# Gram products and squares of the spectral weights ahead of the second sample's first convolution; the first sample's waves ahead of the second's columns

## The chip, the cores and the metric

One Trainium2 chip, all 8 of its cores. The batch of 16 images is cut into 8 pairs, and each core runs the same program on its own two samples, with no exchange between cores. The metric is the device time in microseconds (us) of the slowest core.

## The reference

```python
def reference(x, ...):                                  # x: 16 x 32 x 96 x 96
    x = x + L0(_gn(x))                                  # _gn: every channel to mean 0, variance 1
    return x + L1(_gn(x))

def L0(x):                                              # convolutions with kernels of each sample
    gate = softmax(x.mean(axis=(-2, -1)) @ gate_w.T + gate_b)
    kw1 = einsum('be,eoihw->boihw', gate, experts_w1) + conv1_w      # 32 x 32 x 3 x 3, kw2 alike
    kb1 = gate @ experts_b1 + conv1_b                                # kb2 alike
    out1 = relu(conv3x3_same(x, kw1, kb1))
    return x + conv3x3_same(out1, kw2, kb2)

def L1(x):                                              # low modes of a Fourier transform
    X = einsum('bcnm,in,jm->bcij', x, Px_f, Pt_f)       # 33 x 33 modes kept
    out = einsum('bcij,coij->boij', X, wr + 1j * wi)    # one 32 x 32 matrix for each mode
    return real(einsum('boij,in,jm->bonm', out, Px_i, Pt_i))
```

## The kernel before

A sample lies in the chip's memory as 128 partitions (4 interleaved rows by 32 channels) times 24 row groups times 96 columns. Both samples s = 0, 1 of a core go through these stages. In the names below, name(k, s) is chunk k of sample s.

1. Statistics, gate, blended kernels, then `conv1(k, s)` and `conv2(k, s)`, five chunks each, on TensorE (PE). Every number is split into a high and a low half-precision part, so that a chunk is 9 pairs of matmuls (lines 1088 and 1089). ScalarE (ACT) reads the result of conv1 twice (`relu`, lines 477 and 479), GpSimd (POOL) makes the low part (line 378), VectorE (DVE) copies both into the layout that conv2 wants (`copy_ob`, lines 807 and 808).
2. The residual. Of sample 0 DVE does all five chunks (`add_residual`, line 815); of sample 1 ACT copies four from PSUM (`conv_copy`, line 486) and POOL adds them, and DVE does the fifth. DVE then takes the second normalisation's statistics (`x2_stats` line 824, `x2_gather` lines 828 and 680). PE sums them over partitions (`stats2(s)`, line 1117), and DVE works out scale and offset in ten short steps (`x2_norm(s)`, lines 833 to 836), after which the normalised image is written.
3. The forward transform of a sample is a chain of PE products, each read by ACT (high part) and then by DVE (low part): `transposes(k, s)` with six chunks (line 1132; `t_high` 503, `t_low` 850), `columns(k, s)` with three chunks (line 1153; `y_high` 511, `y_low` 857), `rows_high`, `rows_low` (line 1186; `p_high` 518, `p_low` 863), `complex_waves(s, 0)` and `(s, 1)` (line 1210), whose result ACT and DVE write, with signs, as eight pieces for each sample (`u_out`, lines 538 and 872).
4. `mixing()`: one small matrix for each mode, both samples in one product. Groups of modes are `bank_products(a, v)` (line 1219), the last row of modes is `last_row_products` (line 1231).
5. The scale of the mixed modes comes from the root mean square of the spectral weights. Most of the sum of squares is the trace of `gram`, 80 products of a 128 x 128 block of the weights with itself into one PSUM area (`gram_products`, line 1181); the rest comes from seven `squares(n)` of ACT (line 532). `mixed_norm` (DVE, line 878) reads the trace, a matmul with ones (line 1245) adds up over partitions, and `mixed_scale` (DVE, lines 885, 668 to 675 and 888 to 891) makes the scale `dsc` and `mask_sc`.
6. ACT and DVE pick the modes out of PSUM with that scale: `d_start(a)` (559), `last_row_high` (548, 551), `last_row_low` (900), `d_select(a)` (914), `d_low(a)` (927). Then the way back: `rows_back` (1272), `columns_back` (1294), `final`, and the stores.

The order of each engine's work is the order in which the program is written. An engine takes its instructions strictly in that order and waits on semaphores, so that whatever stands behind a waiting instruction waits too. In the kernel before, the 80 gram products are spread in eight pieces between the products of the forward transforms of both samples:

```python
            conv2(4, 1)
            gram_products(0, 32)
            stats2(1)
            gram_products(32, 34)
            columns(0, 0)
```

`stats2(1)` waits for the spread statistics of sample 1 (`st2_rhs`). `columns(0, 0)` waits for all six `t_low` of sample 0, and `t_low(5, 0)` stands on DVE between `x2_gather(1)` and `x2_norm(1)`. `u_out` of both engines waits for all squares, since the squares are written into the space of `u`.

## Time and profile before

| | us |
|---|---|
| median of 3 runs (142.82 to 145.97) | 144.57 |
| the profiled execution, its own time | 145.48 |
| its span on the slowest core (core 3); the other cores 140.3 to 143.2 | 143.7 |
| PE busy, 1590 matmuls | 97.0 (68%) |
| DVE busy, 297 instructions | 115.2 (80%) |
| ACT busy, 129 instructions | 78.4 (55%) |
| POOL busy, 59 instructions | 46.8 (33%) |
| chain that ended last: DVE 49%, PE 30%, issue 7%, DMA 6%, ACT 4% | |

The span runs from the first to the last instruction of the slowest core; 1.8 us of the profiled time lie around it. Busy shares are means over stages with different limits. The chain that ended last is followed back from the last instruction, at each step to what released it.

### The profile page before, as it was taken

What the parts mean: (1) busy time and instruction counts of PE and PEld (TensorE: products, weight loads), DVE (VectorE), ACT (ScalarE), POOL (GpSimd) and SP (SyncE); (2) the same over time, 40 slices, a digit from 0 to 9 for tenths busy, and PEclk for the clock granted to TensorE, in tenths of its full rate; (3) what the DMA queues carried; (4) which work ended last, traced back from release to release, by engine and by line L of the source; (5) the groups of instructions that cost most, each with busy time, mean ns of one, the idle gap of its engine ahead of it and who ended that gap; (6) DMA issues with size and microseconds to landing.
All of it is one profiled execution on the core that took longest, in us unless ns stands there. A gap on an engine that the chain in (4) does not pass through costs nothing.

```text
span 143.7 us, 3870 instructions; the slowest of 8 cores (140.3 to 143.7 us)
## 1 busy us (share of the span) xinstructions
PE 97.0 (68%) x1590; PEld 65.6 (46%) x1590; DVE 115.2 (80%) x297; ACT 78.4 (55%) x129; POOL 46.8 (33%) x59
## 2 busy tenths in 40 slices
PE   0001719499809993069854999999998895499810
PEld 0001203245505551036432456799987891488710
DVE  3346999999998499999999995899779669659570
ACT  4000997038633399206955587999896193144510
POOL 4000499006640099910853334515400000000540
PEclk9999999999985799658999599999999999789995
DMA  4999999999994000000039493088490000000786
GB/s 133 211 292 275 350 329 342 325 342 322 319 338 179 0 0 0 0 0 0 7 64 191 78 243 90 0 161 172 111 227 5 0 5 5 0 5 20 223 247 178
DMA packets 11649, 20.78 MB, mean 145 GB/s; under 512 B 6832, under 2 KB 9264, under 8 KB 10416
## 3 DMA queue, kind: packets, MB, share of 16 engines
q1 hardware_dynamic: 11632, 20.54, 50.2%
q8 instruction: 12, 0.20, 0.6%
q14 instruction: 5, 0.04, 0.1%
HBM read 15.82 MB, written 4.72 MB: 143 GB/s over the span
## 4 chain that ended last, share of the span: by engine, by line
DVE 49%; PE 30%; issue 7%; DMA 6%; ACT 4%; SPq 1%; DVEq 0%
PE bank L1088 10%; DMA xin<-in_x 6%; PE bank L1272 5%; DVE w2n L783 4%; PE bank L1132 4%; DVE room L718 4%; DVE kwacc L776 4%; PE bank L1153 3%; PE bank L1294 3%; DVE bst L688 3%; DVE w1n L783 3%; DVE bst L824 2%; DVE xin L815 2%; DVE u L872 2%; DVE norm L914 2%
## 5 line engine op out<-in xcount | busy, mean ns | idle before, releaser
L1088 PE MATMUL bank<-room,w1s 128*64 128x480 f16 x90 | 22.9, 419 | 11.2 <-DVE xin L815 9.3
L1088 PE MATMUL bank<-room,w2n 128*64 128x480 f16 (+1 forms) x90 | 23.1, 416 | 4.6 <-DVE room L808 4.6
L1089 PE MATMUL bank<-room,w2s 128*64 128x480 f16 (+1 forms) x90 | 23.2, 417 | 0.0
L1089 PE MATMUL bank<-room,w1n 128*64 128x480 f16 (+1 forms) x90 | 22.2, 411 | 0.0
L1088 PEld LDWEIGHTS bank<-room,w1s 128*64 128x64 f16 x90 | 10.8, 124 | 21.2 <-DVE w1s L786 10.4
L378 POOL TENSOR_TENSOR room<-room 128x480 f16<-128x480 f32 (+3 forms) x16 | 12.4, 774 | 21.9 <-ACT room L479 21.2
L477 ACT ACTIVATE room<-bank,kb,wsc 128x480 f32<-128x480 f32 (+2 forms) x12 | 7.9, 679 | 17.9 <-PE bank L1089 17.9
L1088 PEld LDWEIGHTS bank<-room,w2n 128*64 128x64 f16 x90 | 10.6, 124 | 14.5 <-issue 9.8
L444 ACT ACTIVATE norm<-xin,nrm 128x576 f32<-128x576 f32 (+1 forms) x6 | 6.1, 1020 | 16.4 <-DVE nrm L700 16.4
L434 POOL TENSOR_TENSOR room<-t_hl,room 96x384 f32<-96x384 f32 x4 | 3.4, 861 | 32.4 <-ACT t_hl L578 32.4
L357 POOL TENSOR_TENSOR room<-norm,room 128x576 f16<-128x576 f32 (+1 forms) x5 | 7.4, 1478 | 14.7 <-ACT room L451 14.4
L1089 PEld LDWEIGHTS bank<-room,w1n 128*64 128x64 f16 x90 | 10.8, 124 | 0.4
L1089 PEld LDWEIGHTS bank<-room,w2s 128*64 128x64 f16 x90 | 10.6, 124 | 0.0
L688 DVE BATCH_NORM_STATS2 bst<-xin 128x6 f32<-128x384 f32 x12 | 5.9, 549 | 5.6 <-DMA xin<-in_x 5.6
L1272 PE MATMUL bank<-tab,norm 128*32 128x192 f16 x192 | 7.6, 280 | 3.8 <-issue 3.8
L479 ACT ACTIVATE room<-bank,kb,wsc 128x480 f16<-128x480 f32 (+3 forms) x16 | 9.5, 604 | 0.1
L850 DVE TENSOR_TENSOR t_hl<-bank,t_hl 96x512 f16<-96x512 f32 x12 | 7.7, 678 | 1.6 <-ACT t_hl L503 1.4
L1113 PE MATMUL bank<-slots,cst 128*128 128x12 f32 x4 | 1.0, 316 | 11.7 <-DVE slots L680 11.7
L1219 PE MATMUL bank<-corn,u 128*32 128x128 f32 x272 | 8.2, 274 | 0.5 <-DVE u L872 0.5
L532 ACT ACTIVATE u<-corn 128x640 f32<-128x640 f32 (+3 forms) x7 | 8.3, 1191 | 0.0
L931 DVE SCALAR_TENSOR_TENSOR room<-bank,room 128x384 f16<-128x384 f32 x8 | 4.4, 552 | 4.1 <-ACT room L571 4.1
L1219 PEld LDWEIGHTS bank<-corn,u 128*32 128x32 f32 x272 | 7.3, 110 | 0.8 <-issue 0.7
(151 smaller groups left out, 258.2 us busy)
## 6 DMA issues: line engine op xcount, KB each, us to landing
corn<-in_corners SPq DMA_DIRECT2D x6, 1088.0 KB, 20.4
corn<-in_corners SPq DMA_DIRECT2D x2, 1360.0 KB, 31.9
xin<-in_x SPq DMA_DIRECT2D x6, 384.0 KB, 9.3
x_scratch<-xin SPq DMA_DIRECT2D x8, 288.0 KB, 5.1
room<-x_scratch SPq DMA_DIRECT2D x2, 1152.0 KB, 7.7
out<-room SPq DMA_DIRECT2D x2, 576.0 KB, 4.4
out<-room SPq DMA_DIRECT2D x4, 288.0 KB, 3.9
wx<-in_weights SPq DMA_DIRECT2D x2, 384.0 KB, 8.8
```

The lines of the kernel that those rows point to most:

```text
L357: nc.gpsimd.tensor_tensor(g_b[:, 1, a:b, 1:W + 1], norm[:, a:b], g_b[:, 0, a:b, 1:W + 1], ALU.subtract).then_inc(gl_pool, 1)
L378: nc.gpsimd.tensor_tensor(dst[p0:p1, 1, a:b, 1:W + 1], o32[p0:p1, k, g0:g0 + b - a], dst[p0:p1, 0, a:b, 1:W + 1], ALU.subtract).then_inc(o ...
L477: nc.scalar.activation(o32[0:p1, k, g0:g1], ps[0:p1, g0:g1], ACT.Relu, bias=kb[0:p1, s, 0:1], scale=ps_sc[0:p1, 0:1])
L479: ins = nc.scalar.activation(dst[p0:p1, 0, a:b, 1:W + 1], ps[p0:p1, g0:g0 + b - a], ACT.Relu, bias=kb[p0:p1, s, 0:1], scale=ps_sc[p0:p1, 0:1])
L532: nc.scalar.activation(u_room[:, room:room + b - a], corn_flat[:, a:b], ACT.Square, accum_out=square_sums[:, n:n + 1]).then_inc(squares_do ...
L688: ins = nc.vector.bn_stats(bst[:, k, :], flat[:, 384 * k:384 * k + 384])
L783: ins = nc.vector.tensor_copy(wn[C * q + C:C * q + 2 * C, t, :, C:M], wn[C * q:C * q + C, t, :, 0:C])
L850: nc.vector.tensor_tensor(t_v[1][:, :, cols], t_banks[s][k][0:W, :].rearrange("p (n c) -> p c n", c=C), t_v[0][:, :, cols], ALU.subtract). ...
L1088: nc.tensor.matmul(ps[0:64, 0:ng[0] * W], left[:, wp, d, :], lo[:, gp, a:a + ng[0], d:d + W], **edge)
L1089: ins = nc.tensor.matmul(ps[64:128, 0:ng[1] * W], right[:, wp, d, :], hi[:, gp, a:a + ng[1], d:d + W], **edge)
L1219: ins = nc.tensor.matmul(mix_ps[a][C * k:C * k + C, at:at + P], u[:, v, l, KR * k:KR * k + KR].rearrange("p k q -> p (k q)"), corn[:, v, K ...
L1272: ins = nc.tensor.matmul(zr_ps[k % 3][at:at + LP, S * H * o:S * H * (o + 1)], waves[:, 2 * (2 * k + o) + q], rhs[:, part], start=(n == 0 a ...
```

## The change

On PE, all 80 gram products run in one piece between `conv2` of sample 0 and `conv1` of sample 1; their wait for `nrm2_done` becomes one for `gate_max`. The sum of squares over partitions (`square_total`) stands between `transposes(4, 0)` and `transposes(5, 0)`. `stats2(1)` comes behind `columns(0, 0)` and `columns(1, 0)`, `rows_high(0)` between the transposes of sample 1, and both `complex_waves` of sample 0 stand around `columns(0, 1)`. On ACT, four squares come ahead of `relu(0, 1)`, two between the relus and one ahead of `normalise2(0)`. On DVE, `mixed_norm` moves behind `copy_ob(4, 1)` and `mixed_scale` behind `t_low(4, 0)`. On ACT and DVE the `u_out` of sample 0 are put between the `y_high` and `y_low` of sample 1. The sums of sample 0's second statistics go to another part of the PSUM bank, since the gram matrix now occupies their old place, and the squares are written further back in `u`.

```diff
-        st2_ps = [small_ps[:, 32:32 + R * 3], bank[4][:, 0:R * 3]]
+        st2_ps = [small_ps[:, 3 * P:3 * P + R * 3], bank[4][:, 0:R * 3]]
...
-                act.wait_ge(blended, 2 * S - 1)
-                room = SQ_COLS * (n % SQ_ROOMS)
+                room = EB * DX * C + SQ_COLS * (n % SQ_ROOMS)
...
# ScalarE
+            for n in range(4):
+                squares(n)
             for k in range(3):
                 relu(k, 1)
-            squares(0)
+            squares(4)
             relu(3, 1)
-            squares(1)
+            squares(5)
             relu(4, 1)
             conv_copy(0)
+            squares(6)
             for a in range(0, G, XG):
                 normalise2(0, (a, a + XG))
...
             p_high(0)
-            squares(6)
-            for k in range(YCH):
-                y_high(k, 1)
+            y_high(0, 1)
             u_out(0, U_PARTS[0:2])
+            y_high(1, 1)
+            u_out(0, U_PARTS[2:4])
+            y_high(2, 1)
             p_high(1)
-            u_out(0, U_PARTS[2:4])
             u_out(1, U_PARTS[0:2])
...
# VectorE
             copy_ob(4, 1)
+            mixed_norm()
             x2_stats(0, 1)
...
             t_low(4, 0)
+            mixed_scale()
             x2_stats(3, 1)
             add_residual(4, 1)
...
             p_low(0)
-            for k in range(YCH):
-                y_low(k, 1)
-            u_out(0, U_PARTS[0:1])
+            y_low(0, 1)
+            u_out(0, U_PARTS[0:2])
+            y_low(1, 1)
+            u_out(0, U_PARTS[2:4])
+            y_low(2, 1)
             p_low(1)
-            u_out(0, U_PARTS[1:2])
             u_out(1, U_PARTS[0:2])
-            u_out(0, U_PARTS[2:4])
             u_out(1, U_PARTS[2:4])
-            mixed_norm()
-            mixed_scale()
...
# TensorE
+            gram_products(0, n_gram)
             for k in range(NCH):
                 conv1(k, 1)
...
             transposes(4, 0)
+            square_total()
             transposes(5, 0)
             conv2(4, 1)
-            gram_products(0, 32)
-            stats2(1)
-            gram_products(32, 34)
             columns(0, 0)
             columns(1, 0)
+            stats2(1)
             columns(2, 0)
             for k in range(3):
                 transposes(k, 1)
-            gram_products(34, 42)
+            rows_high(0)
             for k in range(3, TCH):
                 transposes(k, 1)
-            rows_high(0)
             rows_low(0)
-            gram_products(42, 47)
-            columns(0, 1, between=lambda: complex_waves(0, 0))
+            complex_waves(0, 0)
+            columns(0, 1)
+            complex_waves(0, 1)
             columns(1, 1)
             columns(2, 1)
-            complex_waves(0, 1)
             rows_high(1)
-            gram_products(47, 49)
             rows_low(1)
-            gram_products(49, 58)
             complex_waves(1, 0)
-            gram_products(58, 61)
             complex_waves(1, 1)
-            gram_products(61, n_gram)
             mixing()
```

Line numbers of the changed kernel are two lower on DVE (the lines of `mixed_scale` and what stands behind it too), one lower on ACT behind line 528, and on PE two lower up to line 1181.

VectorE between `t_low(4, 0)` and the fifth residual of sample 1. Before (L850 is `t_low(4, 0)`, L824 `x2_stats`, L815 `add_residual(4, 1)`, L828 and L680 `x2_gather(1)`):

```order
L850 TENSOR_TENSOR t_hl<-bank,t_hl 96x32x16
L824 BN_STATS bst<-xin 128x6
L815 SCALAR_TENSOR_TENSOR xin<-bank,wsc,xin 128x384
L824 BN_STATS bst<-xin 128x6
L828 BN_AGGR stat<-bst 128x2
L680 TENSOR_TENSOR slots<-cst,stat 128x12
```

The same place now (L848 is `t_low(4, 0)`, L883 to L889 `mixed_scale`):

```order
L848 TENSOR_TENSOR t_hl<-bank,t_hl 96x32x16
L883 TENSOR_REDUCE dsc<-bank 128x1
L666 TENSOR_SCALAR rtmp<-dsc 128x1
...
L888 TENSOR_SCALAR mask_sc<-cst,dsc 128x4
L889 RECIPROCAL dsc<-dsc 128x1
L822 BN_STATS bst<-xin 128x6
L813 SCALAR_TENSOR_TENSOR xin<-bank,wsc,xin 128x384
```

The twelve instructions of `mixed_scale` stand ahead of the statistics and the residual that complete sample 1.

TensorE from the end of `conv2(4, 1)`. Before (L1181 gram, L1117 `stats2(1)`, L1153 columns, L1132 transposes of sample 1, L1186 rows):

```order
L1181 MATMUL bank<-corn 128x128 x30
L1117 MATMUL bank<-slots,cst 128x12
L1181 MATMUL bank<-corn 128x128 x2
L1153 MATMUL bank<-tab,t_hl 128x34 x96
L1132 MATMUL bank<-cst,norm 96x128 x12
L1181 MATMUL bank<-corn 128x128 x8
L1132 MATMUL bank<-cst,norm 96x128 x12
L1186 MATMUL bank<-tab,y_hl 128x34 x27
L1181 MATMUL bank<-corn 128x128 x5
L1153 MATMUL bank<-tab,t_hl 128x34 x22
L1210 MATMUL bank<-p_hl,tab 128x153 x8
```

The same place now (L1151 columns, L1115 `stats2(1)`, L1130 transposes, L1189 rows, L1213 complex waves):

```order
L1151 MATMUL bank<-tab,t_hl 128x34 x66
L1115 MATMUL bank<-slots,cst 128x12
L1151 MATMUL bank<-tab,t_hl 128x34 x30
L1130 MATMUL bank<-cst,norm 96x128 x12
L1189 MATMUL bank<-tab,y_hl 128x34 x18
L1130 MATMUL bank<-cst,norm 96x128 x12
L1189 MATMUL bank<-tab,y_hl 128x34 x9
L1213 MATMUL bank<-p_hl,tab 128x153 x8
L1151 MATMUL bank<-tab,t_hl 128x34 x33
L1213 MATMUL bank<-p_hl,tab 128x153 x8
```

`stats2(1)` has moved behind 66 column products, the gram products are gone from between, and both complex waves of sample 0 stand ahead of `columns(1, 1)`.

ScalarE in the waves. Before (L518 `p_high`, L511 `y_high(k, 1)`, L532 squares, L538 `u_out`):

```order
L518 ACTIVATE p_hl<-bank 128x306
L532 ACTIVATE u,square_sums<-corn 128x1408
L511 ACTIVATE y_hl<-bank 96x34x11 x2
L511 ACTIVATE y_hl<-bank 96x34x10
L538 ACTIVATE u<-bank,cst 128x2x9x17 x2
L518 ACTIVATE p_hl<-bank 128x306
L538 ACTIVATE u<-bank,cst 128x2x9x17 x6
```

The same place now (L537 `u_out`):

```order
L518 ACTIVATE p_hl<-bank 128x306
L511 ACTIVATE y_hl<-bank 96x34x11
L537 ACTIVATE u<-bank,cst 128x2x9x17 x2
L511 ACTIVATE y_hl<-bank 96x34x11
L537 ACTIVATE u<-bank,cst 128x2x9x17 x2
L511 ACTIVATE y_hl<-bank 96x34x10
L518 ACTIVATE p_hl<-bank 128x306
L537 ACTIVATE u<-bank,cst 128x2x9x17 x4
```

Four of the six `u_out` that stood behind `p_high(1)` remain there, and four now stand between the `y_high` of sample 1.

## Rows read from the trace of the kernel before

**Rows 1.** Cores view: span and granted TensorE clock

```profile
core 3: 143.7 us, clock 0.918
```

**Rows 2.** Chain that ended last, core 3: start, us, what

```profile
94.65 2.56 PE bank L1153 x96
97.22 1.34 PE bank L1132 x12
```

**Rows 3.** Timeline of DVE, core 3: start, us, engine, line, operation [idle before]

```profile
90.66 0.69 DVE L850 TENSOR_TENSOR t_hl<-bank,t_hl 96x512 f16<-96x512 f32 x1
...
92.17 0.62 DVE L815 SCALAR_TENSOR_TENSOR xin<-bank,wsc,xin 128x384 f32<-128x384 f32 x1 [0.22 <-PE bank L1089]
...
93.74 0.17 DVE L680 TENSOR_TENSOR slots<-cst,stat 128x12 f32<-128x12 f32 x1
93.83 0.68 DVE L850 TENSOR_TENSOR t_hl<-bank,t_hl 96x512 f16<-96x512 f32 x1
94.43 0.20 DVE L833 BATCH_NORM_AGGREGATE mv<-bank 128x2 f32<-128x12 f32 x1
...
96.39 0.87 DVE L844 TENSOR_SCALAR norm<-xin,nrm 128x384 f32<-128x384 f32 x2
...
111.50 0.28 DVE L878 SCALAR_TENSOR_TENSOR unread_gram<-bank,cst 128x128 f32<-128x128 f32 x1
...
112.27 0.17 DVE L885 TENSOR_REDUCE dsc<-bank 128x1 f32<-128x8 f32 x1 [0.48 <-PE bank L1245]
```

**Rows 4.** Timeline of ACT, core 3

```profile
81.23 2.87 ACT L496 ACTIVATE norm<-xin,nrm 128x768 f32<-128x768 f32 x3
...
97.81 3.23 ACT L503 CAST t_hl<-bank 96x512 f16<-96x512 f32 x6
...
101.35 1.37 ACT L532 ACTIVATE u<-corn 128x1408 f32<-128x1408 f32 x1
...
102.74 0.48 ACT L511 ACTIVATE y_hl<-bank 96x374 f16<-96x374 f32 x1
...
106.22 3.98 ACT L538 ACTIVATE u<-bank,cst 128x306 f32<-128x306 f32 x6
114.45 0.37 ACT L559 ACTIVATE norm<-bank,mask_sc 128x128 f32<-128x128 f32 x1 [4.25 <-DVE mask_sc L890]
114.72 2.33 ACT L548 ACTIVATE wx<-bank,dsc 8x160 f16<-8x160 f32 x4
```

**Rows 5.** Timeline of PE, core 3

```profile
62.22 0.58 PE L1088 MATMUL bank<-room,w1s 128*64 128x480 f16 x1 [7.22 <-DVE xin L815]
62.59 0.61 PE L1088 MATMUL bank<-room,w1s 128*64 128x480 f16 x1
...
66.12 0.37 PE L1088 MATMUL bank<-room,w1s 128*64 128x480 f16 x1
66.32 0.37 PE L1088 MATMUL bank<-room,w1s 128*64 128x480 f16 x1
...
91.98 2.21 PE L1181 MATMUL bank<-corn 128*128 128x128 bf16 x32
...
101.14 0.70 PE L1153 MATMUL bank<-tab,t_hl 96*128 96x34 f16 x22
...
109.44 1.95 PE L1219 MATMUL bank<-corn,u 128*32 128x128 f32 x64 [0.52 <-DVE u L872]
...
113.06 0.79 PE L1231 MATMUL bank<-corn,u 128*8 128x32 f32 x67
...
124.20 0.83 PE L1272 MATMUL bank<-tab,norm 128*32 128x192 f16 x16 [3.79 <-issue]
```

**Rows 6.** Timeline of PE, core 0, start of `rows_back`

```profile
123.15 0.51 PE L1272 MATMUL bank<-tab,norm 128*32 128x192 f16 x16 [2.12 <-issue]
```

**Rows 7.** Windows, core 3: us, PE, PEld, DVE, ACT, POOL busy (count), clock, DMA, GB/s

```profile
66.00:68.00 2.00, 2.00 (x24) 1.22 (x22) 1.95 (x6) 1.96 (x4) 0.00 (x0) 1.00 0.00 0
124.00:126.00 2.00, 1.80 (x48) 1.83 (x52) 0.75 (x4) 0.28 (x1) 0.00 (x0) 0.50 0.00 0
```

More of the change, by code:

```diff
@@ L617, in _ @@
             conv_copy(2)
-            squares(2)
             conv_copy(3)
@@ L621, in _ @@
             t_high(5, 0)
-            squares(3)
-            squares(4)
-            squares(5)
             y_high(0, 0)
@@ L1174, in gram_products @@
                         pe.wait_ge(corner_ld[k], 32)
-                    pe.wait_ge(nrm2_done, 1)
+                    pe.wait_ge(gate_max, S)
                 for k in range(a, b):
@@ L1183, in gram_products, with square_total @@
                     ins.then_inc(gram_ps, 1)
+            def square_total():
+                pe.wait_ge(sq_rhs, 1)
+                pe.wait_ge(squares_done, len(SQUARES) - 1)
+                nc.tensor.matmul(sq_ps, const("ones"), square_sums[:], start=True, stop=True).then_inc(sq_sum, 1)
             def row_product(s, j, t, w):
@@ L1242, in mixing @@
                 bank_products(1, 0)
-                pe.wait_ge(sq_rhs, 1)
-                pe.wait_ge(squares_done, len(SQUARES) - 1)
-                nc.tensor.matmul(sq_ps, const("ones"), square_sums[:], start=True, stop=True).then_inc(sq_sum, 1)
                 pe.wait_ge(u_scalar, 4)
-                pe.wait_ge(u_vector, 5)
+                pe.wait_ge(u_vector, 4)
                 bank_products(0, 1)
```

## Prediction

> **What bounds the kernel now.** First the cores view: the slowest core is core 3 with 143.7 us at a mean clock of 0.918 [rows 1]; all durations below are this core's. Then the chain that ended last: in the stretch that the change touches it goes through the end of sample 1's convolution, the columns of sample 0 and the transposes of sample 1 from 97.22 us on [rows 2]. The timelines tell what stands behind that. DVE takes the fifth residual of sample 1 at 92.17, 0.22 us after PE gives it, has its statistics spread at 93.91, reads the sums back at 94.43, and writes the normalised image from 96.39 [rows 3]. This stretch is a relay between DVE and PE with almost no slack. At the end of the waves the mixing starts on PE at 109.44 [rows 5]. ACT then has to wait 4.25 us, until 114.45, for `mask_sc` [rows 4], since DVE takes `mixed_norm` only at 111.50, behind its last `u_out`, and `mixed_scale` at 112.27 [rows 3]. So the scale stands on the path at the end, and PE's gram products don't, or hardly.
>
> **The change, part by part, on core 3.**
>
> *Gram products.* 32 of them take 2.21 us, 0.069 us each, at full clock [rows 5]; 80 take 5.5 us. They go into PE's idle 7.22 us ahead of 62.22, where PE waits for DVE's residual of sample 0 [rows 5]. They start at 55.0 and end at 60.5, so I cost them at nothing. Without this cover they would cost 5.5. The idle time left is about 2 us, and conv1 of sample 1 should start at the full clock. In before it starts at half: pairs 0.37 us apart at 62.22, 0.20 at 66.12 [rows 5], some 8 pairs, so PE would be 1.6 us earlier. I credit none of it: DVE is busy 1.95 of 2 us there [rows 7], hands out the next residuals in its own order, and sets the pace.
>
> *Squares on ACT.* Four lie in ACT's idle time ahead of the first relu of sample 1. The seventh (1408 elements, 1.37 us, with its accumulator read about 1.5 [rows 4]) stands ahead of `normalise2(0)`, whose three parts began at 81.23 [rows 4]. The first transposes then start some 0.4 us later, and `t_high(0, 0)`, behind all three parts, 1.6 us later. `transposes(2, 0)` needs `t_low(0, 0)`. I carry +0.6 us up to `t_low(4, 0)`, which ended at 91.3 [rows 3] and now ends at 91.9. The bounds are 0 and 1.5.
>
> *`mixed_scale` in DVE's relay.* From 112.27 to the start of its reader at 114.45 it takes 2.2 us [rows 3, 4]. Its input is there in time, so it doesn't wait, but it stands ahead of the last `x2_stats` of POOL's chunks (0.6 us) and the fifth residual. The residual starts at 91.9 + 2.2 + 0.6 = 94.7 instead of 92.17 [rows 3]. From there to the spread statistics it was 93.91 - 92.17 = 1.74 us: 96.5. **Term A: +2.6.**
>
> *`stats2(1)` behind two column chunks.* These wait for `t_low(5, 0)` (0.6 us), 97.1. The 96 column products took 2.56 us [rows 2], so 66 take 1.76: 98.9. Reading back the sums took 0.4 us from the start of `stats2(1)` and the scale 1.96 (94.43 to 96.39) [rows 3]: the image is written from 101.25. The first half of the 0.87 us [rows 3] releases the first transposes at 101.7. In before they started at 97.22 [rows 2]. That is 4.5 us in all. **Term B: +1.9** beyond A. What queues behind the late image: ACT's and POOL's parts, all transposes, both halves of the forward transform of sample 1.
>
> *The waves.* In before, 12.2 us go from 97.22 to the mixing at 109.44 [rows 2, 5]. Now: six `t_high` at 0.54 us (3.23 for six [rows 4]) end about 4.1 after the first transposes, `p_high(0)` at +4.5, `complex_waves(0, 0)` at +5.1. Only then come `columns(0, 1)`, which in before started at 101.14, +3.9 [rows 5]. The chunk ends at +6.0, and its `y_high`, two `u_out` (0.66 each, 3.98 for six [rows 4]), `y_high` (0.48 [rows 4]), two `u_out` and the last `y_high` follow on ACT. DVE does the same with its own. The last `y_high` comes 1 us later than PE could allow, `y_low` behind it at +10.4. Then rows, `p_high(1)`, two complex waves, and one more `u_out`: the mixing starts at +13.7. The 46 gram products that filled PE between these have gone, but ACT and DVE set the pace. **Term C: +1.5.**
>
> *The scale, gone from the end.* `last_row_high` started at 114.72 [rows 4]. It now waits for the last row's products only. They ended at 113.06 + 0.79 = 113.85, 4.4 us after the mixing began [rows 5], of which 0.8 was the wait for the sum of squares, which has gone: 3.7 with the start. Before it was 114.72 - 109.44 = 5.3. **Term D: -1.5.** The other pickings stand behind it in the same order, with nothing else to gain: PE's last bank was no part of the chain.
>
> *The clock.* With the gram products gone, PE idles from about 93.1 to 97.1, 4 us. After 7.22 us of idle time the matmuls ran at half clock [rows 5], after 3.79 too: 16 products in 0.83 us at 124.20, and the window's clock is 0.50 [rows 5, 7]. After 2.12 on core 0 they took 0.51, the full clock [rows 6]. So I expect the two column chunks at half. There is no column product at half clock in this trace. The nearest rows are those of `rows_back`: 1.6 times longer [rows 5, 6], which would be 1.1 us more; the bounds are 0 and twice, 1.8 us. **Term E: +0.9.** The Trainium skill (TensorE: Matmul & The Clock Gate, "Wait — 56ns, not 53.3ns?") gives N ÷ 1.2 GHz as the spacing of cold matmuls, which for 34 columns is an estimate of 28 ns against the 27 of rows 2. By that rule E would be 0.1 and the sum 4.6; no row here shows a cold product so narrow.
>
> Sum: 2.6 + 1.9 + 1.5 - 1.5 + 0.9 = **+5.4 us**. On the profiled execution's 145.5 this is 150.9; that execution lies 0.9 over the median of 144.57, and from the median it is **150.0 us**, 3.7% longer. About 2% is what a measurement of this kernel can tell from no change: 2.9 us.
>
> **Rivals.**
>
> 1. *The clock stays low through the waves.* If the columns don't bring it back, PE's transposes take twice their time, about 1 us a chunk against ACT's 0.54 [rows 4], and PE sets the pace: +2 us, and the mixing's first banks (1.95 us for 64 products [rows 5]) another 1: 153. For: PE's work is thinner without the gram fill. Against: in the first convolution 3.4 us of work brought it back. 20%.
> 2. *The full clock in the convolutions gives time back.* The same 8 slow pairs stand again between 79.4 and 82.8. If the gram products keep the clock up there too, PE reaches the transposes 1.6 us sooner; with E at its lower end: 147.5. Against: that drop comes 20 us after the gram block, and the seventh square makes the transposes wait for ACT. 13%.
> 3. *Not slower.* The same mechanism also in conv1, where DVE would have to follow PE: 3.3 us given back of 4.5: 145.8. It decides only from where DVE idles ahead of the residuals, which rows 7 speak against. 7%.
> 4. *Only the end counts.* DVE's relay had slack that the trace hides, terms A and B vanish, the tail gives 1.5 and C is half: about 144; with the whole 4.25 us wait of ACT gained it is 141. Against: 0.22 us of idle time ahead of the residual. 4%.
>
> The forecast itself: 56%, 148.5 to 151.5.
>
> **How the numbers follow.** The range takes in rivals 1 and 2: 147.0 to 153.0. Faster by 2% (under 141.7) only in the far end of rival 4: 3%. Within 2% (to 147.5): rest of 4, rival 3 and a third of 2: 12%. Slower: 85%.
>
> **What would show it.** In the changed profile: the gram products between 55 and 61 with no idle time behind them above 2.5 us; `mixed_scale` on DVE ahead of the fifth residual, and this residual 2.5 us later against the first transposes of sample 0; PE idle about 4 us ahead of the columns, with a clock of 0.5 in them (term E); `stats2(1)` 1.8 to 3.5 us behind `t_low(5, 0)`; 13 to 14 us from the first transposes of sample 1 to the mixing; no wait of ACT for `mask_sc`. The prediction is wrong if the residual isn't late, or if the convolutions end more than 1.5 us sooner than before.

## The result, and the profile after

| | before | after |
|---|---|---|
| median of 4 runs on one chip, us | 144.16 (142.82 to 145.97) | 154.78 (154.20 to 154.82) |
| after / before, 95% interval | | 1.074 [1.069, 1.078] |

The changed kernel is 7.4% slower. The forecast was slower, but 150.0 us, and 154.8 lies outside its range of 147 to 153. The direction was right, the size was half of what came.

The cores view of the changed kernel: its slowest core, with span and mean granted clock, against 0.918 in [rows 1].

```profile
core 6: 153.0 us, clock 0.869
```

The page's sums for core 6 and its slices of PE and of the granted clock:

```profile
PE 102.9 (67%) x1590; PEld 71.2 (46%) x1590; DVE 115.4 (75%) x297; ACT 78.9 (52%) x129; POOL 46.9 (31%) x59
...
PE   0003645999099995895589991759845999199920
...
PEclk9999999999857999599977999556975599969996
...
DVE 46%; PE 29%; issue 9%; ACT 6%; DMA 5%; SPq 1%; DVEq 0%; ACTq 0%
```

DVE, ACT and POOL do the same work in nearly the same time as before. PE is busy 5.9 us longer with the same 1590 matmuls, so these ran slower on the whole, and the clock line shows two dips that before does not have: one between 96 and 107 us and a second between 113 and 123. The dips ahead of 84 us stand in before too.

The timeline of PE on core 6 through the changed stretch: start, us, engine, line, operation, count [idle before]. It answers to [rows 5].

```profile
54.36 4.96 PE L1179 MATMUL bank<-corn 128*128 128x128 bf16 x80
...
96.53 2.03 PE L1151 MATMUL bank<-tab,t_hl 96*128 96x34 f16 x66 [4.27 <-DVE t_hl L848]
98.40 0.58 PE L1115 MATMUL bank<-slots,cst 128*128 128x12 f32 x2
...
101.53 2.80 PE L1130 MATMUL bank<-cst,norm 128*96 128x128 f32 x12 [1.68 <-DVE norm L842]
...
107.84 0.73 PE L1213 MATMUL bank<-p_hl,tab 128*128 128x153 f16 x8 [0.83 <-ACT p_hl L518]
...
113.08 1.12 PE L1189 MATMUL bank<-tab,y_hl 96*128 96x34 f16 x27 [1.54 <-ACT y_hl L511]
114.73 2.23 PE L1213 MATMUL bank<-p_hl,tab 128*128 128x153 f16 x16 [0.52 <-ACT p_hl L518]
118.55 4.99 PE L1222 MATMUL bank<-corn,u 128*32 128x128 f32 x96 [1.59 <-DVE u L870]
123.36 0.80 PE L1234 MATMUL bank<-corn,u 128*8 128x32 f32 x67
```

The timeline of DVE on core 6, against [rows 3]:

```profile
90.71 0.69 DVE L848 TENSOR_TENSOR t_hl<-bank,t_hl 96x512 f16<-96x512 f32 x1 [0.19 <-ACT t_hl L503]
91.32 0.15 DVE L883 TENSOR_REDUCE dsc<-bank 128x1 f32<-128x8 f32 x1
...
94.06 0.60 DVE L813 SCALAR_TENSOR_TENSOR xin<-bank,wsc,xin 128x384 f32<-128x384 f32 x1
...
95.62 0.17 DVE L678 TENSOR_TENSOR slots<-cst,stat 128x12 f32<-128x12 f32 x1
...
99.02 0.21 DVE L831 BATCH_NORM_AGGREGATE mv<-bank 128x2 f32<-128x12 f32 x1 [2.63 <-PE bank L1115]
...
100.99 0.87 DVE L842 TENSOR_SCALAR norm<-xin,nrm 128x384 f32<-128x384 f32 x2
```

And the timeline of ACT on core 6, where the last row's modes are picked, against [rows 4]:

```profile
116.55 2.51 ACT L537 ACTIVATE u<-bank,cst 128x306 f32<-128x306 f32 x4 [1.87 <-PE bank L1213]
123.67 0.37 ACT L558 ACTIVATE norm<-bank,mask_sc 128x128 f32<-128x128 f32 x1 [4.61 <-PE bank L1222]
```

`mixed_scale` (from L883) now stands ahead of the fifth residual. The readback of sample 1's sums (L831) waits 2.63 us for `stats2(1)`. ACT's wait of 4.25 us for `mask_sc` has gone from the end, and a wait of 4.61 us for PE's mixing products stands in its place. So the engine that was ahead at the end is now the one that is waited for.

The windows of core 6, columns as in [rows 7], show the clock under these rows:

```profile
60.00:62.00 2.00, 0.31 (x2) 0.22 (x4) 1.87 (x7) 1.27 (x2) 1.05 (x2) 0.90 0.01 4
62.00:64.00 2.00, 2.00 (x12) 1.02 (x10) 1.91 (x6) 0.00 (x0) 0.00 (x0) 0.50 0.00 0
...
96.00:98.00 2.00, 1.47 (x52) 1.50 (x53) 0.39 (x1) 0.34 (x1) 0.00 (x0) 0.50 0.92 172
...
104.00:106.00 2.00, 2.00 (x27) 1.88 (x26) 1.38 (x2) 0.90 (x3) 0.00 (x0) 0.51 0.81 190
...
110.00:112.00 2.00, 1.54 (x62) 1.44 (x58) 2.00 (x4) 2.00 (x5) 0.00 (x0) 1.00 0.03 8
112.00:114.00 2.00, 0.92 (x26) 0.82 (x27) 1.72 (x4) 1.03 (x3) 0.00 (x0) 0.70 0.00 0
114.00:116.00 2.00, 1.48 (x19) 1.38 (x16) 0.48 (x1) 0.43 (x1) 0.00 (x0) 0.50 0.00 0
...
120.00:122.00 2.00, 2.00 (x48) 2.00 (x43) 0.00 (x0) 0.00 (x0) 0.00 (x0) 0.50 0.04 8
124.00:126.00 2.00, 2.00 (x92) 2.00 (x82) 1.05 (x3) 1.75 (x4) 0.00 (x0) 1.00 0.03 8
```

The clock is at half from 96 to about 106, is back at full by 110, and falls again at 113, where PE idles 1.54 us behind the last columns. It comes back only within the mixing, which has by then run 96 products in 4.99 us. In before, the first 64 took 1.95 [rows 5].

The times of one core hide how steady this is over the cores. For all kernels of this study the same seven moments were read from the timelines of all 8 cores, each counted from the start of the core's own last product of `conv2(4, 0)`, and the median over the cores was taken:

| kernel | transposes(0,0) | 5th residual | image | mixing | last_row_high | rows_back | end |
|---|---|---|---|---|---|---|---|
| before | 28.66 | 37.39 | 41.61 | 54.69 | 59.99 | 69.47 | 88.31 |
| after | 29.09 | 39.95 | 46.88 | 64.42 | 70.03 | 79.55 | 98.84 |
| a1_scale_late | 29.12 | 38.28 | 45.15 | 63.27 | 69.12 | 78.64 | 98.25 |
| a2_stats_first | 29.01 | 39.88 | 44.27 | 61.00 | 66.59 | 76.11 | 95.46 |
| a3_fill | 29.00 | 39.92 | 46.43 | 62.01 | 65.93 | 75.44 | 94.56 |
| b1_gram_early | 29.12 | 38.13 | 42.35 | 56.03 | 61.71 | 71.18 | 90.89 |
| b2_gram_early_dummy | 29.13 | 38.14 | 42.36 | 57.80 | 62.96 | 72.43 | 92.91 |
| a4_waves_old | 29.09 | 39.95 | 46.88 | 61.00 | 65.24 | 74.76 | 94.44 |
| a7_fill_waves | 29.02 | 39.88 | 46.80 | 63.36 | 66.91 | 76.44 | 94.50 |
| b4_scale_early | 29.08 | 39.94 | 44.14 | 59.95 | 64.44 | 73.93 | 94.84 |
| a5_both | 29.10 | 38.27 | 42.49 | 59.09 | 64.09 | 73.59 | 92.78 |
| a9_stats_waves | 29.11 | 39.97 | 44.36 | 58.20 | 63.27 | 72.78 | 92.62 |
| c2_gap_fill | 28.79 | 38.30 | 42.52 | 55.37 | 60.56 | 70.07 | 89.30 |
| c3_gap | 28.83 | 38.20 | 42.43 | 57.03 | 61.18 | 70.69 | 89.98 |

"Image" is the start of DVE's two writes of sample 1's normalised image, "mixing" PE's first mixing product. The 10.5 us between the first two rows come as: 2.56 to the fifth residual, 2.71 from there to the image, 4.46 from the image to the mixing, 0.31 up to `last_row_high`, 0.04 up to `rows_back` and 0.45 behind it. Behind `rows_back` all these kernels run the same code, and it took from 18.06 to 20.91 us; so less than 1 us in the last column says little, and the columns ahead of it say more. The profile of c2_gap_fill alone is of an execution counted to the chip's slower state (145.44 us, 1.6% above the fastest of its kernel), though neither die lags in it (142.1 and 141.9 us).

### The profile page after: what moved, and what is told of

Its sections match the earlier page's. It is cut to its first block, busy times and chain, and to the rows that moved or that the text cites. A ratio compares the mean times of both kernels' runs of the same rounds, so it can differ in the third digit from the quotient of the medians.

```text
span 153.0 us, 3865 instructions; the slowest of 8 cores (149.7 to 153.0 us)
## 1 busy us (share of the span) xinstructions
PE 102.9 (67%) x1590; PEld 71.2 (46%) x1590; DVE 115.4 (75%) x297; ACT 78.9 (52%) x129; POOL 46.9 (31%) x59
## 4 chain that ended last, share of the span: by engine, by line
DVE 46%; PE 29%; issue 9%; ACT 6%; DMA 5%; SPq 1%; DVEq 0%; ACTq 0%
PE bank L1086 7%; DMA sml<-in_small 5%; PE bank L1272 5%; PE bank L1130 4%; DVE w2n L781 4%; DVE room L716 4%; DVE kwacc L774 3%; PE bank L1222 3%; PE bank L1294 2%; DVE w1n L781 2%; DVE bst L822 2%; DVE xin L813 2%; DVE room L805 2%; PE bank L1213 2%; DVE norm L912 2%
## 5 line engine op out<-in xcount | busy, mean ns | idle before, releaser
L378 POOL TENSOR_TENSOR room<-room 128x480 f16<-128x480 f32 (+3 forms) x16 | 12.4, 778 | 21.8 <-ACT room L479 21.0
L477 ACT ACTIVATE room<-bank,kb,wsc 128x480 f32<-128x480 f32 (+2 forms) x12 | 8.0, 680 | 12.5 <-PE bank L1087 12.4
L1222 PE MATMUL bank<-corn,u 128*32 128x128 f32 x272 | 10.1, 319 | 1.6 <-DVE u L870 1.6
L1222 PEld LDWEIGHTS bank<-corn,u 128*32 128x32 f32 x272 | 9.5, 131 | 2.0 <-issue 1.9
L848 DVE TENSOR_TENSOR t_hl<-bank,t_hl 96x512 f16<-96x512 f32 x12 | 8.0, 683 | 2.8 <-ACT t_hl L503 2.7
L1130 PE MATMUL bank<-cst,norm 128*96 128x128 f32 x48 | 8.5, 331 | 2.0 <-DVE norm L842 1.7
L912 DVE SCALAR_TENSOR_TENSOR norm<-bank,mask_sc,norm 128x128 f32<-128x128 f32 (+2 forms) x15 | 5.1, 341 | 4.9 <-ACT norm L558 4.6
L1151 PE MATMUL bank<-tab,t_hl 96*128 96x34 f16 x192 | 5.8, 184 | 4.3 <-DVE t_hl L848 4.3
```

Source lines behind the costliest of these rows:

```text
L378: nc.gpsimd.tensor_tensor(dst[p0:p1, 1, a:b, 1:W + 1], o32[p0:p1, k, g0:g0 + b - a], dst[p0:p1, 0, a:b, 1:W + 1], ALU.subtract).then_inc(o ...
L477: nc.scalar.activation(o32[0:p1, k, g0:g1], ps[0:p1, g0:g1], ACT.Relu, bias=kb[0:p1, s, 0:1], scale=ps_sc[0:p1, 0:1])
L848: nc.vector.tensor_tensor(t_v[1][:, :, cols], t_banks[s][k][0:W, :].rearrange("p (n c) -> p c n", c=C), t_v[0][:, :, cols], ALU.subtract). ...
L912: ins = nc.vector.scalar_tensor_tensor(out=sel, in0=ps[:, k], scalar=mask_sc[:, k:k + 1], in1=sel, op0=ALU.mult, op1=ALU.add)
L1130: ins = nc.tensor.transpose(t_banks[s][k][0:W, P * q:P * q + P], norm[:, TG * k + q, :], const("ident"))
L1222: ins = nc.tensor.matmul(mix_ps[a][C * k:C * k + C, at:at + P], u[:, v, l, KR * k:KR * k + KR].rearrange("p k q -> p (k q)"), corn[:, v, K ...
```

## The experiments

The theory after the result: three changes of order (scale in DVE's relay, `stats2(1)` behind the columns, the waves) cost about what was forecast, and the loss of the gram products from the gaps between PE's other work costs the rest through the clock. The rival: the clock matters only in the columns, and the waves are slow because of their order.

**Undo one part of the relay.** First `mixed_scale` on DVE, put back behind the waves:

```diff
             t_low(4, 0)
-            mixed_scale()
             x2_stats(3, 1)
...
             u_out(1, U_PARTS[2:4])
+            mixed_scale()
```

> The changed kernel (154.8 us) with mixed_scale back on DVE behind the last u_out, nothing else undone. Theory order (each misplaced step costs its own length): DVE reaches the fifth residual 2.2 us sooner, and pays about 0.8 for the scale ahead of d_start again because the mixing's first banks hide part of it: 152.5 to 153.5. Theory clock (the half clock of TensorE is the larger part, and it comes from TensorE's 4.3 us of idle time ahead of the columns): the idle time falls to about 2.1 us, the clock stays up in the columns and the transposes of sample 1, and the gain is 2.2 plus about 2 to 3: 149.5 to 151.

Measured: ratio to before 1.065 [1.058, 1.073]. The residual came 1.67 us sooner (38.28), the image 1.73, the mixing 1.15, the end 0.59. The step takes the time that it was charged with, but most of the gain is lost further on. Both dips of the clock are still there, and the timeline of PE on core 0 has all of it:

```profile
93.73 1.95 PE L1151 MATMUL bank<-tab,t_hl 96*128 96x34 f16 x66 [2.61 <-DVE t_hl L848]
...
98.65 2.80 PE L1130 MATMUL bank<-cst,norm 128*96 128x128 f32 x12 [1.68 <-DVE norm L842]
...
112.45 2.23 PE L1213 MATMUL bank<-p_hl,tab 128*128 128x153 f16 x16 [0.52 <-ACT p_hl L518]
116.28 5.35 PE L1222 MATMUL bank<-corn,u 128*32 128x128 f32 x96 [1.59 <-DVE u L870]
```

The 96 mixing products took 5.35 us on this core and 4.99 on core 6 of the changed kernel, and from the image to the mixing it was 18.12 us instead of 17.54: a stretch that starts sooner doesn't win if the clock comes back no sooner. The clock theory missed too, in the form in which it was put there: the idle time ahead of the columns fell from 4.27 to 2.61 us on every core, and the clock still fell on all of them.

Then `stats2(1)` on PE, ahead of the columns again:

```diff
             conv2(4, 1)
+            stats2(1)
             columns(0, 0)
             columns(1, 0)
-            stats2(1)
             columns(2, 0)
```

> The changed kernel with stats2(1) ahead of columns(0, 0) again. Both theories: the image of sample 1 is ready 2.3 us sooner, of which 1.9 count (term B), since the columns of sample 0 must run in any case; the clock is at half from before the columns on. About 152.5; 154 or more would mean that the place of stats2(1) costs nothing.

Measured: 1.046 [1.036, 1.056]. From the residual to the image it was 4.39 us instead of 6.93, so the order alone costs 2.54; 4.22 had been there in before. The mixing and the end came 3.4 us sooner, 1.1 more than the 2.3 expected. In core 0's timeline the second twelve transposes run at full speed (1.50 us, against 2.12 on core 6 of the changed kernel). This is the dearest line of the relay.

Both together:

> The changed kernel with mixed_scale at the end of DVE's waves again and stats2(1) ahead of columns(0, 0) again. What differs from the kernel with early gram products (image 42.3, mixing 56.0 us after the end of sample 0's conv2) is the order of the waves alone. Theory order at full clock: 1.6 us more from the image to the mixing. Theory clock: the new order opens idle time on TensorE, the clock falls for the complex waves and the mixing too, and it is 3 to 3.5 more up to the mixing and another 1.5 in its first banks: 149.5 to 151 on a chip where before takes 144.5.

Measured: 1.027 [1.017, 1.038]; the image at 42.49, the end at 92.78, 6.1 us sooner than in the changed kernel. With `stats2(1)` in front, the late scale is worth 2.7 us at the end (95.46 to 92.78), while it was worth 0.6 behind the columns. The two are not additive. The clock in the waves stays low here too, although the relay is as fast as in b1_gram_early below.

**Give PE something to do in the gaps.** a3_fill is the changed kernel with 40 products of a constant by itself (`warm`, 512 columns, L1075), into PSUM areas that nobody reads at that time; nothing is taken away. They stand where PE idles: 16 behind the last convolution, 6 ahead of the transposes, the others in the waves.

```diff
             conv2(4, 1)
+            pe.wait_ge(c2_copy, 1)
+            warm(16, bank[0])
             columns(0, 0)
...
             columns(2, 0)
+            warm(6, bank[0])
             for k in range(3):
...
             rows_low(0)
+            warm(4, fw[0])
             complex_waves(0, 0)
...
             columns(2, 1)
+            warm(6, bank[0])
             rows_high(1)
             rows_low(1)
+            warm(2, fw[1])
             complex_waves(1, 0)
             complex_waves(1, 1)
+            warm(6, fw[1])
             mixing()
```

> The changed kernel with 40 matmuls of 512 columns that compute nothing needed, in TensorE's idle gaps: 16 ahead of columns(0, 0), 6 ahead of the transposes of sample 1, 4 ahead of complex_waves(0, 0), 6 ahead of rows_high(1), 2 behind rows_low(1), 6 ahead of the mixing. Theory clock: granted clock 1.0 from 92 to 130 us and 4 to 5 us less: 150. Theory order: the clock is 1.0 but the time stays within 1 us of 154.8, as ACT and DVE set the pace.

Measured: 1.044 [1.036, 1.051], 4.3 us sooner at the end, with the order of the changed kernel untouched. The timeline of PE on core 1:

```profile
91.25 3.63 PE L1075 MATMUL bank<-cst 128*128 128x512 f16 x16
95.60 1.81 PE L1151 MATMUL bank<-tab,t_hl 96*128 96x34 f16 x66 [0.72 <-DVE t_hl L848]
97.26 0.37 PE L1115 MATMUL bank<-slots,cst 128*128 128x12 f32 x2
...
98.27 2.73 PE L1075 MATMUL bank<-cst 128*128 128x512 f16 x6
100.78 1.77 PE L1130 MATMUL bank<-cst,norm 128*96 128x128 f32 x12
...
102.84 1.49 PE L1130 MATMUL bank<-cst,norm 128*96 128x128 f32 x12
...
112.39 1.29 PE L1213 MATMUL bank<-p_hl,tab 128*128 128x153 f16 x16
...
115.30 2.83 PE L1222 MATMUL bank<-corn,u 128*32 128x128 f32 x96 [0.32 <-DVE u L870]
```

The same 16 wave products take 1.29 us and not 2.23, the same 96 mixing products 2.83 and not 4.99. So the second dip is one of the clock, and it goes when the gaps are filled, on all 8 cores. The first dip went on cores 0, 2, 4 and 5 and moved to about 97 to 102 us on the other four. This is what PE's windows on core 1 show (us, PE busy, clock, DMA share, GB/s):

```profile
96.00:98.00 2.00, 2.00 (x80) 0.99 0.91 174
98.00:100.00 2.00, 2.00 (x21) 0.50 0.95 208
100.00:102.00 2.00, 2.00 (x12) 0.66 0.46 94
```

PE was busy all of the time from 98 to 100 us, and the clock was at half. The 6 fillers took 2.73 us in it and pushed the transposes back. On core 0, with the same fillers and a gap of 0.73 us ahead of the columns, the same time looks like this:

```profile
98.00:100.00 2.00, 1.51 (x12) 1.00 0.85 165
```

a7_fill_waves keeps only the last three of these pieces (6, 2 and 6 products):

> The changed kernel with fill on TensorE only from rows_high(1) on: 6 matmuls of 512 columns ahead of rows_high(1), 2 behind rows_low(1), 6 ahead of the mixing. It tells the two half-clock stretches apart. Theory clock: the second stretch (113 to 123 us) goes away, worth 1.0 in the complex waves and 2.0 in the mixing's first 96 products: 151.5 to 152. If the first stretch is the one that matters: over 153.5.

Measured: 1.021 [1.006, 1.036] against before on another chip, where before itself took 146.9 to 148.5 us, so that the table is the better comparison. The waves gain 1.1 us up to the mixing and 2.1 more up to `last_row_high` (3.55 us from the mixing on, against 5.61). 14 fillers in three gaps give back 3.1 us by `rows_back`, with the clock at 1.00 in the mixing on all 8 cores. The rival falls with this run.

**The order of the waves.** The changed kernel with the order of before on PE, ACT and DVE between the transposes of sample 1 and the mixing:

```diff
-            rows_high(0)
             for k in range(3, TCH):
                 transposes(k, 1)
+            rows_high(0)
             rows_low(0)
-            complex_waves(0, 0)
-            columns(0, 1)
-            complex_waves(0, 1)
+            columns(0, 1, between=lambda: complex_waves(0, 0))
             columns(1, 1)
             columns(2, 1)
+            complex_waves(0, 1)
```

with `y_high`, `y_low` and `u_out` of ACT and DVE as in before.

> The changed kernel (154.8 us) with the waves in the order of before on PE, ACT and DVE (rows_high(0) behind all transposes, complex_waves(0, 0) inside columns(0, 1), complex_waves(0, 1) behind columns(2, 1), u_out of sample 0 behind the y_high and y_low). Theory order: the new order costs the 2.6 us that the run with full clock showed from the image to the mixing, so 152 to 152.5. Theory clock alone: no gain, 154 to 155.

Measured: 1.016 [1.002, 1.031] on the second chip. From the image to the mixing 14.12 us instead of 17.54, and 4.24 instead of 5.61 to `last_row_high`. The old order is worth 4.4 us at the end, 3 times the +1.5 that was forecast for the new one. The timeline of PE on core 0:

```profile
109.83 1.29 PE L1212 MATMUL bank<-p_hl,tab 128*128 128x153 f16 x16 [0.60 <-ACT p_hl L518]
112.71 1.96 PE L1221 MATMUL bank<-corn,u 128*32 128x128 f32 x64 [1.59 <-DVE u L869]
```

and on core 7:

```profile
112.96 4.50 PE L1221 MATMUL bank<-corn,u 128*32 128x128 f32 x96 [1.59 <-DVE u L869]
```

The old order leaves PE no gap behind the columns, and the waves of sample 1 run at full clock. The gap of 1.59 us ahead of the mixing stays on every core, but only core 7 runs the mixing slowly behind it; on the other seven the first 96 products run at a clock of 1.00. So the two causes hang together: the new order makes more gaps, and with them the clock goes, on all 8 cores of the changed kernel and on one here.

The old waves with `stats2(1)` in front as well:

> The changed kernel with stats2(1) first again and the waves in the order of before; what is left of the change is the early gram products and squares and mixed_scale in DVE's relay. Against the kernel with early gram products alone (+1.4% over before): term A costs 1.8 us at the fifth residual (39.9 against 38.1 us), the scale gone from the end gives back 1.3 to 1.5 with full clock, nothing at half clock. Theory order: within 0.6 us of it, +1.6% over before. Theory clock: the longer idle time ahead of stats2(1) costs one more microsecond, +2.3%.

Measured: 1.032 [1.018, 1.047] on the third chip. The image at 44.36, the end at 92.62, 6.2 us sooner than in the changed kernel. That is 1.7 us behind b1_gram_early below, where the theory of the order had expected at most 0.6 and that of the clock one more.

**The gram move alone.** b1_gram_early starts from the kernel before. All 80 gram products go ahead of `conv1(0, 1)`, and the squares go where the change puts them. `mixed_norm`, the sum over partitions, `mixed_scale`, `stats2(1)` and the waves stay as in before.

```diff
+            gram_products(0, n_gram)
             for k in range(NCH):
                 conv1(k, 1)
...
             conv2(4, 1)
-            gram_products(0, 32)
             stats2(1)
-            gram_products(32, 34)
             columns(0, 0)
```

> The kernel before (144.2 us) with the 80 gram products in one piece ahead of conv1 of sample 1 and the seven squares where the change puts them, all else as before (mixed_norm, the sum of squares, mixed_scale, stats2(1), the waves). Theory order: harmless, 144 to 145. Theory clock: TensorE loses its fill between the transforms, the clock falls somewhere between 92 and 112 us and the time is 146 to 148.

Measured: 1.014 [1.006, 1.021]; 2.6 us later at the end. 0.46 us are there at the first transposes and 0.74 at the fifth residual, which I put down to the seventh square: in c3_gap below, where no square stands ahead of `normalise2(0)`, the first transposes are 0.17 late. Beyond these 0.74 it loses 0.6 up to the mixing, 1.0 up to `last_row_high` and 1.8 up to the end. On cores 3, 5 and 6 PE also stood still for 0.8 to 0.9 us in the transposes with the releaser "issue"; the other five lose 0.4 to 0.9 us from the image to the mixing without such a stop. PE's timeline on core 6 has an idle time of 1.92 us ahead of `stats2(1)`:

```profile
93.34 0.39 PE L1114 MATMUL bank<-slots,cst 128*128 128x12 f32 x2 [1.92 <-DVE slots L677]
```

and the windows of that core show the clock at half behind it:

```profile
94.00:96.00 2.00, 1.97 (x74) 2.00 (x75) 1.69 (x11) 0.49 (x2) 0.10 (x1) 0.72 0.92 172
96.00:98.00 2.00, 2.00 (x36) 1.94 (x33) 1.95 (x5) 1.66 (x4) 2.00 (x3) 0.50 0.95 204
```

a5_both differs from b1_gram_early in the order of the waves and in little else. It is 2.9 us slower from the image to the mixing (16.60 against 13.68). That is the whole price of the new wave order up to the mixing, gaps included.

b2_gram_early_dummy adds to b1_gram_early, in all eight old places, products of the same form as the gram's, whose result nobody reads:

```diff
+            gram_fill(0, 32)
             stats2(1)
+            gram_fill(32, 34)
             columns(0, 0)
```

> Gram products in one piece and squares early (146.5 us alone, in the run before), plus 80 products of the same form and operands, with a result that nobody reads, in the eight places where the gram products stood. Theory clock: TensorE stays at the full clock between 92 and 110 us and the 1.4 us lost there come back; what the seventh square costs ahead of normalise2(0), about 0.6, stays: 145. Theory order: the fill costs time or nothing, 146.5 or more.

Measured: 1.019 [0.986, 1.052], and 2.0 us later at the end than b1_gram_early. The fillers kept the clock at full up to 106, but then this stands in PE's timeline, on core 7:

```profile
106.39 0.30 PE L1215 MATMUL bank<-p_hl,tab 128*128 128x153 f16 x2
109.83 0.93 PE L1215 MATMUL bank<-p_hl,tab 128*128 128x153 f16 x6 [3.13 <-issue]
```

In the middle of the 8 products of `complex_waves(1, 1)`, PE stood still for 3.13 us and waited for nothing that the profile shows. On core 0 it was 2.95, on the others between 0.4 and 3.1, always ahead of the same product. So the time of this run doesn't answer what perfect fill is worth. Core 6, where the stop was shortest (0.38 us), comes nearest: 12.95 us from the first transposes to the mixing, against 12.4 on all cores of before. Stops of this kind are not new either: in before PE stands 1.3 to 1.6 us with "issue" within the mixing on cores 0, 2 and 6.

b4_scale_early is b2_gram_early_dummy with `mixed_norm`, the sum over partitions and `mixed_scale` in the places of the change (its first fillers write into another bank, behind a wait for ACT's last copy):

> The kernel with early gram products, early squares and the dummy fill, and in addition mixed_norm, the sum of squares and mixed_scale where the change puts them (DVE ahead of the fifth residual of sample 1). TensorE is kept busy, so this is the price of term A against term D with the clock held. Theory order: +2.0 for the later residual, -1.3 to -1.5 for the scale gone from the end: 0.5 to 0.8 over the dummy kernel, 145.5 to 146. If the relay had slack: 1.4 under it.

Measured: 1.027 [1.014, 1.041]. The residual is late again by 1.8 us (39.94 against 38.14), the image by 1.78, and from the mixing to `last_row_high` it takes 4.49 us instead of 5.16. So the scale's move costs 1.8 and gives back 0.7, with a stop of 0.6 to 2.5 us ahead of `complex_waves(1, 1)` here too; at the end it is 1.9 us later, not the 0.5 to 0.8 expected. The clock was not held throughout: on six of the cores it fell for the transposes (0.50 from 100 to 102 us on core 0), and it was at 1.00 in the mixing on seven.

**An attempt at a faster kernel.** c2_gap_fill starts from b1_gram_early. The scale is worked out in DVE's idle time ahead of the last chunks of the residual, squares are earlier by one relu, and 8 fillers stand ahead of `stats2(1)`:

```diff
+            mixed_norm()
...
             t_low(1, 0)
+            mixed_scale()
...
-            conv2(2, 1)
+            conv2(2, 1, midway=square_total)
...
+            pe.wait_ge(c2_copy, 1)
+            warm(8, bank[0])
             stats2(1)
```

> A version meant to be faster than both: early gram products; all squares ahead of relu(4, 1), so that none stands ahead of normalise2(0); the sum of squares in the middle of conv2(2, 1) and mixed_scale behind t_low(1, 0), where DVE waited 1.4 us; stats2 and waves as before; 8 matmuls of 512 columns ahead of stats2(1) against the falling clock. If DVE's gap takes the scale: fifth residual at 37.4 to 37.7, scale gone from the end 1.3 to 1.5: 0.99 of before. If the clock still falls in the columns and transposes: 1.00.

c3_gap is the same without the 8 fillers:

> The same without the 8 matmuls. Theory clock: the clock falls from the columns on as it did with the early gram products alone, 0.5 to 1.5 us more than with them. Theory order: no difference, or less by what the matmuls take.

Measured: c2_gap_fill 0.993 [0.987, 0.999], c3_gap 1.012 [1.005, 1.018]. The first is under 1% from before, less than a measurement of this kernel can tell from no change, and no version is shown to be faster. With 8 fillers, 1.9 us in an idle gap, the mixing starts 1.7 us sooner (57.03 to 55.37) and the end comes 0.7 sooner. Not all of the 1.7 is the clock: on four cores of c3_gap PE stood 1.0 to 1.3 us in the transposes with "issue"; on the other four the stretch from the image to the mixing is 0.6 to 0.9 us longer than in c2_gap_fill. The scale in the DVE gap was not free: the residual came at 38.30, against 37.39 in before and the 37.4 to 37.7 expected. And the clock fell once more behind the gap ahead of the mixing, on all 8 cores of c2_gap_fill, here in PE's timeline on core 3:

```profile
93.89 2.56 PE L1149 MATMUL bank<-tab,t_hl 96*128 96x34 f16 x96 [0.29 <-DVE t_hl L846]
...
97.96 1.49 PE L1128 MATMUL bank<-cst,norm 128*96 128x128 f32 x12 [0.17 <-DVE y_hl L853]
...
108.47 4.43 PE L1220 MATMUL bank<-corn,u 128*32 128x128 f32 x96 [1.59 <-DVE u L868]
```

## Why the prediction was right in direction and wrong in size

*Gram products.* They run from 54.36 to 59.32 in PE's idle time, as said (4.96 us, not 5.5), and cost nothing there. The 2.37 us left are as forecast too. But conv1 did not start at the full clock: 0.50 in the window from 62 to 64. That step missed. It changed nothing in the sum, since nothing had been credited.

*Squares.* +0.43 at the first transposes, forecast 0.4. Right.

*Term A, `mixed_scale` in the relay.* Forecast +2.6, measured +2.56 at the residual. a1_scale_late gets back 1.67 of it; of the other 0.9, b1_gram_early shows 0.74, put down to the squares. Right in place and size.

*Term B, `stats2(1)` behind the columns.* Forecast at the image: 101.25 - 96.39 = 4.9 us with A; measured 5.27. The order alone is 2.54 (a2_stats_first). The readback came 0.62 us behind the start of `stats2(1)` (98.40 to 99.02), 0.2 more than at full clock. Right, with 0.4 missing.

*Term E, the clock of the columns.* Forecast +0.9. PE idled 4.27 us and the clock was at half, as said. But 66 products took 98.40 - 96.53 = 1.87 us, 28.3 ns each, against 97.26 - 95.60 = 1.66 us, 25.2 ns each, at full clock (a3_fill): 0.2 us. The Trainium skill (TensorE: Matmul & The Clock Gate, "Wait — 56ns, not 53.3ns?") had N ÷ 1.2 GHz, an estimate of 28 ns for 34 columns; this trace agrees. The prediction set that figure aside for a row of another shape. What is not narrow pays: 12 transposes took 2.80 us, against 1.49 at full clock in a3_fill.

*Term C, the waves.* Forecast +1.5, measured +4.46. On the four cores of a3_fill whose clock stayed up all the way the stretch took 15.15 us, against 13.08 in before. That makes 2.1 for the order itself, 0.6 more than forecast. The other 2.4 go with the clock: at half in the transposes, and again from 113 on, with gaps of 1.54, 0.52 and 1.59 us. The first of these the new order makes; in the other two gram products had stood. From the first transposes to the mixing it was 118.55 - 101.53 = 17.0 us, where 13 to 14 had been named as the sign; in before it was 109.44 - 97.06 = 12.4, by this line of PE on core 3:

```profile
97.06 1.50 PE L1132 MATMUL bank<-cst,norm 128*96 128x128 f32 x12
```

*Term D, the scale gone from the end.* Forecast -1.5, measured +0.31. The mechanism holds: no wait for `mask_sc`, and with the clock up it takes 3.92 us (a3_fill) or 3.55 (a7_fill_waves) instead of 5.30, a gain of 1.4 to 1.75. At half clock the mixing took all of it: 2.2 us more for 96 products.

*The sum.* The order's part: 2.6 + 2.5 + 2.1 - 1.4 = 5.8 us, forecast 4.5. The rest of the 10.5, some 4.7 us, is put down to the clock, forecast 0.9; a3_fill takes back 4.3 with fillers alone. The step that failed is the one on the clock. It looked at one gap, in front of the columns, and priced only the work right behind it. For the waves it noted that the gram products between the pieces had gone, and drew from it only that ACT and DVE set the pace, not that PE now idles four more times. Rival 1 came nearest: it named the slow transposes and the slow mixing, with 20% and 3 us. But it had the clock stay low throughout, while on core 6 it was back at full from 106 to 112 us and then fell a second time, and the slow mixing lasted for 96 products and not 64. The rows on gap lengths that the step went by didn't carry either: the prediction had a row at full clock behind 2.12 us of idle time, and the clock fell behind 2.61 us (a1_scale_late) and behind 1.92 (b1_gram_early), on every core of both. Rivals 2, 3 and 4 fell: the convolutions gave nothing back (+0.43 at the first transposes), and the relay had no slack.

That the three effects can't be charged one by one is itself a finding. Undoing the scale alone gives 0.6, undoing it beside `stats2(1)` 2.7 (up to `rows_back` 0.9 and 2.5).

## What to carry to other kernels

Work on an engine that "is not the bound" can still be holding its clock: before moving filler out of gaps, list every gap that opens, the short ones that follow each other too, and price all work behind them at half clock by its own shape, not only the work behind the longest gap. Take that price as a bound, since the same gap cost the clock on some cores and not on others. Hold the narrow products at nearly their old price and the 128-column ones at nearly twice. And in a relay between two engines, a step of 2 us put into it for a wait elsewhere is paid in full at once, while its gain at the end is only collected if the engine that then takes over is at speed.

## What the runs showed of the hardware that was not expected

- The granted clock fell to 0.50 in a stretch in which PE was busy 2.00 of 2 us with products of 34 and then of 512 columns (a3_fill, 98 to 100 us), and the gap ahead of it had been only 0.72 us; on four other cores of the same execution it stayed at 1.00. After the gram block of 4.96 us and a gap of 2.37 us it fell as well. Why it did stays open; no run here was made to settle it.
- Behind the same gap of 1.59 us, in the same order of the waves, the first 96 mixing products ran at a clock of 1.00 on seven cores of a4_waves_old, six of b1_gram_early, three of c3_gap, one of a9_stats_waves and none of c2_gap_fill. The length of a gap alone doesn't tell; what decides stays open.
- What half clock costs depends on the shape: columns of 34 elements 1.12 times (28.3 against 25.2 ns each), 12 transposes in full precision 2.80 against 1.49 us, 16 wave products of 153 columns 2.23 against 1.29, 96 mixing products 4.99 against 2.83.
- With 80 more products PE stopped for up to 3.13 us with the releaser "issue", ahead of the same product on every core of b2_gram_early_dummy. Shorter stops of this kind stand in before, b1_gram_early and c3_gap. The cause was not tried.
